# An attention stage and the stage behind it in one block, with shared buffers and early loads

## The edit

The two stages share one block. The buffers of the second lie over dead ones of the first: over queries and keys (`again`), over `hT` and `latT`, and the second weights of the experts (`w_all`) over probabilities, values and scores (`arena`). Accumulators are shared in the same way. SyncE issues the loads of group 0 and the gains of the first sequence ahead of the last pair's scales; TensorE does tiles 0 and 1 of group 0 within the attention's tail. Waits for single semaphores stand where the stages met. The gains of the other sequences are loaded one at a time. GpSimd names the rows of a group one group later than before, behind the reciprocal roots.

```diff
+        arena = sb("arena", [P, E * FC * C])
+        w_all = arena[:, :].rearrange("p (e n) -> p e n", e=E)
...
-            attend(nc, sb, ps, sem, wq, wku, v_d, y_d, r_d, hT, latT, ident, causal)
-        with ExitStack() as mem:
-            w_all = sb("w_all", [P, E, FC * C], ctx=mem)
+            with ExitStack() as first:
+                qk = [sb(f"qk{k}", [P, 3, 2, T], F32R, ctx=first) for k in range(2)]
+                parts = sb("parts", [P, 2, 2, T], F32R, ctx=first)
+            again = sb("again", [P, 16 * T], ctx=mem)
+            p_s = [ps(f"p_s{k}", T, mem) for k in range(2)]
+            p_t = ps("p_t", 2 * 512, mem)
...
+            with nc.Block() as block:
+                @block.sync
+                def _(sp):
+                    attention[0](sp)
+                    behind[0](sp)
...
# attend, SyncE
         both(sp, body)
+        early_loads(sp)
         spread_scales(NP - 1)
# attend, GpSimd
         both(pool, body)
-                for k in range(2):
-                    pool.wait_ge(y_out[k], DMA * NP // 2)
# attend, TensorE
         both(pe, body)
+        early_tile(pe, 0)
         turn(NP - 1, UNITS - 2)
         values(NP - 1, 1, QT - 2)
         turn(NP - 1, UNITS - 1)
         pe.wait_ge(invT_copied, NP - 1)
         turn_scales(NP - 1)
+        early_tile(pe, 1)
         values(NP - 1, 1, QT - 1)
...
# after
+    p_o, p_x, p_r, p_k = p_s, p_t, p_y, p_p
...
     def load(sp, g):
         b, half = g // GB, g % GB
+        if half == 0:
+            for k in range(2):
+                sp.wait_ge(taken["y_out"][k], DMA * PAIRS // 2 * (b + 1))
...
+    def load_gains(eng, b):
+        eng.dma_start(mod_bc[:, b, :, :].rearrange("p a c -> p (a c)"),
+                      mod_d[b, 2 * C:6 * C].partition_broadcast(P)).then_inc(bc_in[b], DMA)
+
+    def early_loads(sp):
+        sp.wait_ge(taken["s_done"], UNITS * (NP - 1))
         sp.dma_start(w_o[:, :, :], wo.rearrange("(a p) n -> p a n", p=P)).then_inc(o_in, DMA)
+        for c in range(2):
+            sp.wait_ge(taken["qk_ready"][1][c], 12 * DMA * NP // 2)
+        load(sp, 0)
+        sp.wait_ge(taken["projected"], 4 * NP)
+        load_gains(sp, 0)
...
# after, GpSimd
         for g in range(GROUPS):
             rsqrt(g, 0)
             if g > 1:
                 send(g - 2, range(EARLY, TOP * G))
-                    name_rows(g)
             rsqrt(g, 1)
             times_gain(g)
             if g > 0:
+                name_rows(g - 1)
                 send(g - 1, range(EARLY))
         send(GROUPS - 2, range(EARLY, TOP * G))
+        name_rows(GROUPS - 1)
         send(GROUPS - 1, range(TOP * G))
...
# after, TensorE
+    def early_tile(pe, j):
+        if j == 0:
+            pe.wait_ge(taken["max_done"], UNITS * NP - 1)
+            pe.wait_ge(o_in, DMA)
+        project(pe, 0, (j,))
...
-                project(0, range(G))
+        project(pe, 0, (2, 3))
         pe.wait_ge(g_in, DMA)
+        pe.wait_ge(taken["max_done"], UNITS * NP)
...
# after, ScalarE
             normalise(g)
+            if g % GB == 0 and g // GB + 1 < B:
+                load_gains(act, g // GB + 1)
```

More of the change, by code:

```diff
@@ L88, in inc, with __init__, take @@
         return self.base + self.k
+class Cutter:
+    def __init__(self, tile):
+        self.tile, self.at = tile, 0
+    def take(self, n):
+        self.at += n
+        assert self.at <= self.tile.shape[-1]
+        return self.tile[:, self.at - n:self.at]
 def over(ap, axis, count):
@@ new lines, in block_kernel @@
+            again = sb("again", [P, 16 * T], ctx=mem)
+            p_s = [ps(f"p_s{k}", T, mem) for k in range(2)]
+            p_t = ps("p_t", 2 * 512, mem)
+            p_y = ps("p_y", 512, mem)
+            p_p = ps("p_p", 512, mem)
+            taken = {n: sem("a_" + n) for n in ("s_done", "max_done", "y_copied", "invT_copied", "pT_act", "pT_dve", "projected")}
+            taken["y_out"] = [sem(f"a_y_out{k}") for k in range(2)]
+            taken["qk_ready"] = [[sem(f"a_qk_ready{k}{c}") for c in range(2)] for k in range(2)]
@@ new lines, in block_kernel @@
+            shared = (arena, qk, parts, again, p_s, p_t, p_y, p_p, taken)
+            behind, early_loads, early_tile = after(
+                nc, sb, sem, mem, shared, xf, outf, y_d, wo, wg, w2, w_all, w_in, rows_d, hT, latT, ident, mhalf,
+                before_me, ones_bf, iota_e, base_e, mod_d, counts, idb, pad, iota_t, steps, tri8, plan_e, plan_r)
+            attention = attend(nc, sb, sem, mem, shared, wq, wku, v_d, y_d, r_d, hT, latT, ident, causal,
+                               early_loads, early_tile)
@@ new lines, in block_kernel, with _ @@
+            with nc.Block() as block:
[3 more added lines that the diff above has]
+                    behind[0](sp)
+                @block.gpsimd
+                def _(pool):
+                    attention[1](pool)
+                    behind[1](pool)
+                @block.tensor
+                def _(pe):
+                    attention[2](pe)
+                    behind[2](pe)
+                @block.scalar
+                def _(act):
+                    attention[3](act)
+                    behind[3](act)
+                @block.vector
+                def _(dve):
+                    attention[4](dve)
+                    behind[4](dve)
@@ L179, in opening @@
+        experts(nc, sb, ps, sem, w1, w_all, w_in, rows_d, gain_d, outf, b2, ident, bias1, norm_g, norm_b,
+                plan_e, plan_r)
 def opening(nc, sb, ps, sem, v):
@@ new lines, in attend, with both, half, column @@
+def attend(nc, sb, sem, mem, shared, wq, wku, v_d, y_d, r_d, hT, latT, ident, causal, early_loads, early_tile):
+    arena, qk, parts, again, p_s, p_t, p_y, p_p, taken = shared
+    q_s = [qk[k][:, 0, :, :] for k in range(2)]
+    k_a = [qk[k][:, 1, :, :] for k in range(2)]
+    k_b = [qk[k][:, 2, :, :] for k in range(2)]
+    high = parts[:, 0, :, :]
+    low = parts[:, 1, :, :]
+    w_q = sb("a_wq", [P, 2, KC, P], ctx=mem)
+    w_k = sb("a_wk", [R, 2, P], ctx=mem)
+    cut = Cutter(arena)
+    prob = cut.take(4 * T).rearrange("p (a t) -> p a t", a=4)
+    probT = cut.take(4 * T).rearrange("p (i h j c) -> p i h j c", i=2, h=2, j=QT)
+    vals = cut.take(2 * T).rearrange("p (k j n) -> p k j n", k=2, j=QT)
+    scor = cut.take(2 * T).rearrange("p (h t) -> p h t", h=2)
+    yT = cut.take(2 * T).rearrange("p (k t) -> p k t", k=2)
+    scales = cut.take(T)
+    nmax = sb("a_nmax", [P, 2, UNITS], ctx=mem)
+    rsum = sb("a_rsum", [P, 2, UNITS], ctx=mem)
+    rinv = sb("a_rinv", [P, UNITS], ctx=mem)
+    rinvT = sb("a_rinvT", [UNITS, P], ctx=mem)
+    spot = sb("a_spot", [P, 4], ctx=mem)
+    w_ready = [sem(f"a_w_ready{k}") for k in range(2)]
+    v_ready = [sem(f"a_v_ready{k}") for k in range(2)]
+    qk_ready = taken["qk_ready"]
+    y_out = taken["y_out"]
+    projected = taken["projected"]
+    high_done = sem("a_high_done")
+    low_done = sem("a_low_done")
+    s_done = taken["s_done"]
+    max_done = taken["max_done"]
+    exp_done = sem("a_exp_done")
+    t_done = sem("a_t_done")
+    pT_act = taken["pT_act"]
+    pT_dve = taken["pT_dve"]
+    pv_done = sem("a_pv_done")
+    y_copied = taken["y_copied"]
+    inv_done = sem("a_inv_done")
+    invT_done = sem("a_invT_done")
+    invT_copied = taken["invT_copied"]
+    scales_out = sem("a_scales_out")
+    scales_in = sem("a_scales_in")
+    scaled = sem("a_scaled")
+    QK = 12 * DMA
+    NA, ND = ACT_BEFORE[NR], DVE_BEFORE[NR]
+    def both(eng, body):
+        body(0, 0)
+        body(1, 1)
+        with eng.Fori(1, NP // 2 - 1) as m:
+            body(2 * m, 0)
+            body(2 * m + 1, 1)
+        body(NP - 2, 0)
+        body(NP - 1, 1)
+    def half(n, k):
+        return n // 2 if isinstance(n, int) else (n - k) // 2
+    def column(n):
+        return (n // PAIRS) * T
+    def is_first(n):
+        return isinstance(n, int) and n == 0
+    def is_last(n):
+        return isinstance(n, int) and n == NP - 1
+    def sync(sp):
+        def load_weights(n, k):
+            p = n % PAIRS
+            need(sp, projected, 4 * (n - 1))
+            sp.dma_start(w_q[:, k, :, :], wq[:, ds(p * P, P)].rearrange("(k p) n -> p k n", p=P)).then_inc(w_ready[k], DMA)
+            sp.dma_start(w_k[:, k, :], wku[:, ds(p * P, P)]).then_inc(w_ready[k], DMA)
+        def load_values(n, k):
+            p = n % PAIRS
+            need(sp, pv_done, QT * (n - 1))
+            sp.dma_start(vals[:, k, :, :], v_d[ds(column(n), T), ds(p * P, P)].rearrange("(j p) n -> p j n", p=P)).then_inc(v_ready[k], DMA)
+        def lay_out(n, k, c):
+            lo, hi = slice(0, D), slice(D, P)
+            col = slice(c * 512, (c + 1) * 512)
+            def move(dst, src):
+                sp.dma_start(dst.bitcast(F32), src.bitcast(F32)).then_inc(qk_ready[k][c], DMA)
+            sp.wait_ge(low_done, 4 * n + 2 * c + 1)
+            move(q_s[k][lo, 0, col], high[lo, 0, col])
+            move(q_s[k][hi, 0, col], low[lo, 0, col])
```

(235 more changed lines are left out.)

1050 lines of the change are left out of this document (365 added, 685 removed).

## The program it belongs to

```python
h = _layernorm(x) * (1 + ca) + sa
x = x + ga * attention(h) @ w_out        # q, k, v; causal softmax; y
h = _layernorm(x) * (1 + cb) + sb
# experts: scores = h @ Wg; top 2 of 8; softmax of the two
# xhat = normalised h; hid = relu((xhat*gamma_e + beta_e) @ W1_e + b1_e)
# out_e = hid @ W2_e + b2_e + h;  y = sum of gate_e * out_e
x = x + gb * experts(h)
```

## Where the time went without the edit

| | |
|---|---|
| runs of the kernel before | 1939.91, 1942.2, 1944.02 us (median 1942.2) |
| profiled execution, own time | 1940.65 us |
| its span | 1939.0 us |
| mean granted TensorE clock | 0.967 |
| busy, share of the span | TensorE 93%, VectorE 57%, ScalarE 43%, GpSimd 22% |
| last attention matmuls begin | 1176.0 us |
| first projection matmul begins | 1207.7 us |
| first expert row load goes out | 1403.4 us |

### Its profile

How to read it: one execution, slowest core, us unless ns; L and a number is a source line. 1 busy time by engine, 2 the same in 40 slices (tenths; PEclk the granted TensorE clock), 3 DMA queues, 4 the chain that set the end, 5 groups by cost and what they waited for, 6 DMA issues and landing times. The chain is left out here.

```text
span 1939.0 us, 46375 instructions
## 1 busy us (share of the span) xinstructions
PE 1810.4 (93%) x13484; PEld 1479.1 (76%) x13485; DVE 1101.2 (57%) x3467; ACT 832.8 (43%) x2023; POOL 424.0 (22%) x484
## 2 busy tenths in 40 slices
PE   6979999999999999999999993998189999999997
PEld 3438777777777777777777783887189999999997
DVE  5526676767666666666666661688533333333332
ACT  2326666666666666666666661222111111111111
POOL 1000101010101010101010101277524334334333
PEclk9979999999999999999999996999599999999999
DMA  4675565757575757565656545478577777777774
GB/s 155 242 205 126 146 161 139 165 133 172 125 175 128 172 133 167 138 162 143 157 137 162 142 110 163 162 229 278 184 211 201 197 197 198 201 191 204 195 194 118
DMA packets 240453, 330.56 MB, mean 170 GB/s; under 512 B 24256, under 2 KB 159276, under 8 KB 240272
## 3 DMA queue, kind: packets, MB, share of 16 engines
q1 hardware_dynamic: 213312, 279.02, 52.1%
q0 software_dynamic: 21312, 42.98, 11.1%
q10 hardware_dynamic: 5776, 7.93, 1.2%
HBM read 173.05 MB, written 57.03 MB: 119 GB/s over the span
## 5 line engine op out<-in xcount | busy, mean ns | idle before, releaser
L821 DVE CUSTOM_DVE_ANT_0 a_s<-a_ps,causal 128x640 f32<-128x640 f32 (+7 forms) x512 | 385.6, 753 | 304.0 <-issue 238.0
L775 ACT ACTIVATE a_p<-a_s,a_nmax 128x640 f32<-128x640 f32 (+7 forms) x512 | 398.7, 779 | 59.2 <-DVE a_nmax L821 51.8
L700 PE MATMUL a_ps<-a_ka,a_q 128*128 128x512 f32 (+2 forms) x768 | 352.4, 459 | 0.7 <-DMA a_kb<-a_low 0.7
L715 PE MATMUL a_pt<-ident,a_p 128*128 128x128 f32 x2304 | 336.6, 273 | 0.1
L729 PE MATMUL a_py<-a_pT,a_v 128*64 128x128 f32 x4608 | 308.1, 278 | 0.9 <-issue 0.9
L788 ACT COPY a_pT<-a_pt 128x512 f32<-128x512 f32 (+3 forms) x448 | 191.4, 457 | 256.7 <-PE a_pt L715 256.7
L715 PEld LDWEIGHTS a_pt<-ident,a_p 128*128 128x128 f32 x2304 | 272.3, 141 | 27.4 <-issue 0.6
L662 POOL TENSOR_TENSOR a_yT<-a_yT,a_scales 128x1024 f32<-128x1024 f32 x32 | 75.2, 2351 | 981.9 <-DMA a_scales<-row_scales 981.9
L729 PEld LDWEIGHTS a_py<-a_pT,a_v 128*64 128x64 f32 x4608 | 246.3, 136 | 43.7 <-issue 43.0
L1454 ACT ACTIVATE e_hT<-e_ph,channels 128x128 f32<-128x128 f32 x284 | 81.0, 368 | 461.2 <-PE e_ph L1414 461.2
L1414 PEld LDWEIGHTS e_ph<-e_xT,e_w 128*128 128x128 f32 x2272 | 266.1, 193 | 7.1 <-DVE e_xT L1467 2.3
(11 more groups left out here) (158 smaller groups left out, 1671.9 us busy)
## 6 DMA issues: line engine op xcount, KB each, us to landing
e_w<-in_L_ffn_W_dram SPq DMA_DIRECT2D x71, 1024.0 KB, 8.4
values<-b_v SPq DMA_DIRECT2D x32, 512.0 KB, 2.9
a_v<-values SPq DMA_DIRECT2D x32, 512.0 KB, 4.3
a_q<-a_high SPq DMA_DIRECT2D x128, 128.0 KB, 3.3
a_q<-a_low SPq DMA_DIRECT2D x128, 128.0 KB, 3.2
a_ka<-a_high SPq DMA_DIRECT2D x128, 128.0 KB, 2.9
a_ka<-a_low SPq DMA_DIRECT2D x128, 128.0 KB, 2.9
a_kb<-a_high SPq DMA_DIRECT2D x128, 128.0 KB, 2.5
```

The lines of the kernel that those rows point to most:

```text
L700: mm = pe.matmul(p_s[h][:, at:at + w], q_s[k][:, h, i * P:(i + 1) * P], keys[:, h, at:at + w], start=(part == 0), stop=(part == 1))
L715: mm = pe.transpose(p_t[at % 2][:, (j % 4) * P:(j % 4 + 1) * P], prob[:, u % 4, j * P:(j + 1) * P], ident[:, :])
L775: act.activation(prob[:, u % 4, 0:w], scor[:, u % 2, 0:w], ACT.Exp, scale=-1.0, bias=nmax[:, k, u:u + 1], accum_out=rsum[:, k, u:u + 1]).t ...
L821: dve.tensor_tensor_reduce(out=scor[:, h, 0:w], in0=p_s[h][:, 0:w], in1=causal[:, T - w:T], scale=-SCALE, scalar=3e38, op0=ALU.add, op1=AL ...
```

## Measured

The kernel now needs 1.3% less time.

| | before | changed kernel |
|---|---|---|
| median of four runs | 1941.06 us | 1915.72 us |
| lowest to highest | 1937.38 to 1944.02 us | 1913.54 to 1920.08 us |
| profiled execution, own time | 1940.65 us | 1914.28 us |
| its span | 1939.0 us | 1912.6 us |
| mean granted TensorE clock | 0.967 | 0.977 |

The ratio is 0.9873, with a 95% interval from 0.9847 to 0.9899: faster by 25 us. The forecast was 1910 us, with a range from 1899 to 1920.

What follows compares the result with a forecast made beforehand. TensorE was taken to set the order where the change acts, waiting 29.8 us for the second stage's loads. 1942.2 less 25 (path) less 7 (later naming) gave 1910 us, 8 chances in 10 between 1899 and 1920.

Steps and rivals of the forecast that it cites:

- the first projection needs nothing of the last pair: Start of the second stage: the first projection needs only the first batch, written long before, so the 29.8 us wait can shrink.
- The loads come late for a tile in the tail: Attention's tail: early loads issue at about 1169, take an estimated 9 us, so TensorE stands still for 7 us.
- The forecast's own branch of 1903 us: Attention's tail: if the early loads land before 1173 us, the time is 1903 us instead of 1910.
- 25 us off the path: Between attention and first projections: fourth tile done at about 1199 instead of 1224.1 us, slow first matmuls among the gain.
- 7 us from the later naming of rows: Second stage's last two groups: naming rows behind the reciprocal roots removes GpSimd and VectorE waits, 7 us; nothing in the middle.
- The meeting at the stage's end keeps its duration: After the second stage: the steady groups, the plan and the experts were to keep their durations, so no change.
- The way to slower: Second group's rows, queued behind last scales and gains: 5 us longer for each of eight groups, 1950 us; slower overall 0.03.
- a case with the second gain at nothing: Whole kernel: if the stall is longer and the later naming of rows gains nothing, 1920 us.

## Review

### Why the prediction was right in direction and size, and which terms missed

**The main cause.** The change is faster because TensorE no longer waits 29.8 us between the attention and the first projection. Two things stood there one behind the other, the meeting of the engines at the block's end and the loads behind it, and both had to go. With the engines joined and the loads left behind the last scales, TensorE still waited 12.5 us and the kernel took 1921.6 us; with the loads early but the block split again, it waited 21.3 us and the kernel took 1930.4 us; with both gone and no tiles in the tail, the wait was 0.2 us and the time 1912.3 us, against 1939.9 before. The two parts do not simply add: up to the fourth tile, joining alone gained 16.7 us, early loads alone 8.9, both together 31.9. With two blocks and early loads the attention's last store, ahead of which its block cannot end, came 16.6 us behind the last attention matmul, where it was 8.2 before: the store of the last scales went out 2.8 us later, behind the issue of the early loads on SyncE, and their spreading followed after 7.75 us instead of 2.37, while the DMA engines were full. That the full engines are the reason is not tested by itself, and no run shows what the kernel before paid for the landing of that last store, for which no variant waits at the block's end. That the first projection needs nothing of the last pair, as forecast, is what makes it possible.

**The loads come late for a tile in the tail: held.** The forecast put a 7 us wait inside the attention's tail, since the queue issues the loads behind the scales of the pair before. It was 7.17 us. That it came out so close is in part luck, for two errors cancelled: counted from the last batch of 24 value matmuls, the loads went out about 2 us sooner than the forecast had them, and they took 11.4 us to the first matmul where it had estimated 9 (11.5 us also with the loads behind the last scales). With the loads issued some 28 us sooner, during the last pair, the wait was gone and the first tile's matmuls took 3.72 us. With the tiles taken out of the tail, the tail's own work covered the wait, and the fourth tile was done 8.3 us sooner. The forecast's own branch of 1903 us, for loads landed before 1173 us, took off the whole 7 us; by its terms a landing at 1173 still leaves 2 us of wait, so 1905. With the loads sooner the kernel took 1911.0 us. So the two early tiles, which look like the finest part of the change, cost where they stand: an instruction that waits holds all that are behind it on its engine. The whole distance to the experts was 6.3 us shorter without them; by medians it was 3.5 us, within what the runs scatter.

**25 us off the path: nearly.** The forecast had the fourth tile done 25 us sooner. It came 54.5 us behind the last common value matmuls before, 30.9 after: 23.6 us. The forecast had each of the four tiles at 3.8 us. The first took 5.97, because the clock had fallen in the wait. These rows give the busy times and the granted clock of the changed kernel (the first column is the stretch, the last three the clock as a share of full speed, the DMA share and GB/s):

```profile
1170.00:1172.00 2.00, 0.00 (x0) 0.00 (x0) 0.00 (x0) 0.00 (x0) 0.55 (x1) 1.00 1.09 356
...
1175.00:1177.00 2.00, 2.00 (x5) 1.65 (x6) 0.00 (x0) 0.00 (x0) 0.00 (x0) 0.50 1.04 388
1177.00:1179.00 2.00, 2.00 (x7) 1.56 (x6) 0.00 (x0) 0.00 (x0) 0.00 (x0) 0.50 1.10 374
...
1180.00:1190.00 10.00, 10.00 (x99) 8.63 (x97) 1.76 (x4) 1.07 (x2) 0.00 (x0) 1.00 0.18 47
```

TensorE's wait began at 1167.8 us. In the wait the clock fell from 1.00 (2.4 GHz) to 0.50 (1.2 GHz), where it was for most of the first tile, and it is 1.00 in the stretch behind.

**7 us from the later naming of rows: mis-sized, by half.** This is the step that failed. "Over the stage's last two groups I count 7 us; in the middle TensorE is nearly full, so nothing." The seven steps between residuals did shorten, from 131.2 to 124.7 us, and 6.5 us is close to the number by luck, for 3.4 of it came from the first six steps (109.3 to 105.9) and only 3.1 from the last (21.9 to 18.8); the last two together gave 3.2 where 7 were counted. "Nearly full" was a right reading: in the five steps from 1238.6 to 1333.4 us of the kernel before, TensorE was busy for 90.6 of 94.8 us. But the same five steps took 91.4 us in the changed kernel, with TensorE busy for 86.4 of them and the clock at 1.00 instead of 0.96, so "so nothing" did not follow. The last five steps of the changed kernel are 18.8 to 18.9 us one like the other, and VectorE's part of each reads so:

```profile
1256.00 1.53 DVE L1258 TENSOR_SCALAR latT<-hT,c_mv,c_rstd 128x256 f32<-128x256 f32 x4 [1.55 <-POOL c_rstd L1071]
...
1265.40 1.28 DVE L1248 TENSOR_TENSOR latT<-p_s,hT 128x512 f32<-128x512 f32 x2
1266.72 2.28 DVE L1251 TENSOR_TENSOR hT<-latT,again 128x1024 f32<-128x1024 f32 x1
...
1274.80 1.53 DVE L1258 TENSOR_SCALAR latT<-hT,c_mv,c_rstd 128x256 f32<-128x256 f32 x4 [1.55 <-POOL c_rstd L1071]
```

VectorE is busy for 16.5 of the 18.8 us and idle for 1.55 us of the rest, waiting for the root; TensorE waits for VectorE 1.67 us in the same step:

```profile
1278.90 1.09 PE L1141 MATMUL p_t<-ident,hT 128*128 128x128 f32 x8 [1.67 <-DVE hT L1264]
```

Then the count stopped too soon: what has to end is not the last residual but the last of GpSimd's 16 stores. They started 22.4 us behind the last residual instead of 19.8 and took 20.5 instead of 19.6, so 3.4 us went back. With the naming alone put back to its old place the kernel took 1919.3 us instead of 1915.7, with intervals that overlap; by the trace the move is worth 3.1 us.

**The meeting at the stage's end keeps its duration: missed.** From the last indirect store to the experts' first load it took 8.3 us before and 11.0 us in the changed kernel, and 10.9 to 11.0 in the four variants with a single block. With the block split again it was 8.4. So the one long block costs 2.6 us of the gain. What spends them is open. No DMA packet moves between 1367.3 and 1375.6 us, the silent stretch behind the last rows. The Trainium skill, "Runtime: NRT & Kernel Launch", section "Instruction fetch mechanics", says that a taken branch to a target outside the fetched pages waits for a DMA of instructions; here the trace does not bear it out as the cause, as it shows no such transfer from the last store to the experts' first load, and 53 packets of kind "instruction" in the whole execution in every one of these kernels, before and after.

**The way to slower did not come.** The forecast's strongest way was a rhythm 5 us longer per group, as the second group's rows would queue behind scales and gains. The steps were 0.9 us shorter on average (131.2 to 124.7 over seven). Only without tiles in the tail did these rows come late, by 2.4 us, once, behind scales that the early loads had held up.

**The sum.** By the trace: 23.6 at the join, 3.1 from the naming, less 2.6 at the block's end, makes 24.1 us; the two single executions differ by 2.3 us more outside. Forecast were 25 + 7 = 32 us, measured by medians 25.3. The direction and the range held, at the upper end, for the two missed terms (3.9 and 2.6 us) and the slow first tile; the range also held a case with the second gain at nothing.

### What to carry to other kernels

When two stages are joined, count the engines' meeting and the next stage's loads as two waits in series: taking one away leaves the other. Ask, too, what the early loads delay: here it was the last scales, on the same queue and the same DMA engines. Put work of the next stage into a tail only behind a load that has surely landed, or behind the tail's last own instructions; an engine in order pays every early wait with all that stands behind it. And follow a saved wait to the instruction that really ends the stage: another engine's issue rate may end it.

### What the runs showed of the hardware beyond that

Two operations of VectorE lengthened beside GpSimd's product of 128x1024 (2.35 us). Before, the one of 4 elements a partition (`c_nb`) started with it and took 2.31 us (the one at 1353.10 us), where it takes 0.15 us else; in the last five groups of the changed kernel it is the sum of 128x1024, 2.28 us instead of 1.23 (the one at 1266.72 us above):

```profile
1265.33 0.15 DVE L1271 SCALAR_TENSOR_TENSOR c_nb<-c_mv,c_rstd 128x4 f32<-128x4 f32 x1
```

Both have two inputs in SBUF. The Trainium skill, "SBUF — State Buffer", section "Who interferes with whom", says that such an instruction of VectorE contends with one of GpSimd that reads SBUF. The trace agrees: whichever of the two stands beside the product is the long one, and with the naming put back it is `c_nb` again, 2.31 us. So the later naming did not take this wait away but moved it, with 1.05 us left instead of 2.16.
